# Layer 0: one run for self-attention's maxima, score products of 256 columns, and router logits formed in film's feed-forward

### Which function is being tuned?

```python
# self-attention of layer 0: 16 heads of 8, 128 positions, 32 batches
scores = jnp.einsum('bhqd,bhkd->bhqk', Q, K) / jnp.sqrt(jnp.float32(HEAD_DIM))
flow = scores - scores.transpose(0, 1, 3, 2)
w = jax.nn.softmax(flow, axis=-1)
flowed = jnp.einsum('bhqk,bhkd->bhqd', w, V)
gate = jax.nn.sigmoid(jnp.concatenate([x, flowed], axis=-1) @ Wg + bg)
y = x + gate * flowed
return layernorm(y) * gamma + beta
# end of film's cross-attention: feed-forward on xt, then a layer norm, a residual and a layer norm
h = layernorm(xt, g_ffn, b_ffn)
xt = xt + gelu(h @ W1 + b1) @ W2 + b2
x = _layernorm(x + layernorm(xt, g_norm_out, b_norm_out))
# mixture of experts of layer 0: router first, top 1 of E = 8
red = x @ w_red
wg_n = wg / jnp.maximum(jnp.linalg.norm(wg, axis=1, keepdims=True), 0.0001)
logits = red @ wg_n.T
gates = jax.nn.softmax(logits, axis=1)
idx = jnp.argmax(gates, axis=1)
```

### Which lines change?

In self-attention the score products take 256 columns each (8 matrix products per step instead of 16). The two halves of the maxima are still taken by two reductions, but there is one transpose, one copy out of the accumulator (on ScalarE; VectorE's copy is gone) and one run of 16 adding products over all four banks. Both exponentials wait for that one run, and both products of the weights with V (`attended`) now stand ahead of the transpose on TensorE. The buffers of the maxima alternate by step.

The router's work moves from the start of the expert stage into film's feed-forward. The router weights are made in its first two iterations; from group 5 on, the group that lies five behind is turned, copied by ScalarE, multiplied and copied to a buffer of the whole kernel; the last five groups follow after the last group's own products. The splitting of the second bias moves behind the choice of expert.

```diff
+        self.router_logits = sb("router_logits", [T, B, E])
...
@@ -1589,26 +1587,24 @@
 
                         at(pe, P_ready[0], n - 1)
                         at(pe, P_ready[1], n - 1)
+                    for a in range(2):
+                        for j in range(4):
+                            last = pe.matmul(scores[:, j, 2 * a * T:2 * (a + 1) * T], As[n % 2][rows(j), a, :],
+                                             Bs[n % 2][rows(j), 2 * a:2 * a + 2, :].rearrange("p c t -> p (c t)"),
+                                             start=a == 0, stop=False, skip_group_check=True)
+                    last.then_inc(s_psum, 1)
+
+                def turn_max():
+                    at(pe, max_ready, n, 2)
+                    pe.transpose(mT_ps, mpad[n % 2][:].rearrange("t j r -> t (j r)"), core.ident[:]).then_inc(mT_psum, 1)
+
+                def add_max():
+                    at(pe, mT_ready, n)
                     for c in range(4):
                         for j in range(4):
-                            last = pe.matmul(scores[:, j, c * T:(c + 1) * T], As[n % 2][rows(j), c // 2, :], Bs[n % 2][rows(j), c, :],
-                                             start=c == 0, stop=False, skip_group_check=True)
-                    last.then_inc(s_psum, 1)
-
-                def turn_max(half):
-                    at(pe, max_ready[half], n)
-                    if half:
-
-                        at(pe, mT_ready[0], n)
-                    pe.transpose(mT_ps[half], mpad[half][:].rearrange("t j r -> t (j r)"), core.ident[:]).then_inc(mT_psum[half], 1)
-
-                def add_max(half):
-                    at(pe, mT_ready[half], n)
-                    for c in range(4):
-                        for j in (2 * half, 2 * half + 1):
-                            last = pe.matmul(scores[:, j, c * T:(c + 1) * T], sel[rows(j), c, :], mT[half][rows(j), :],
+                            last = pe.matmul(scores[:, j, c * T:(c + 1) * T], sel[rows(j), c, :], mT[n % 2][rows(j), :],
                                              start=False, stop=True, skip_group_check=True)
-                    last.then_inc(added[half], 1)
+                    last.then_inc(added, 1)
 
...
-                if has(n):
-                    if n >= 3:
-
-                        at(pe, y_read, n - 3)
-                    turn_max(0)
...
                     attended(0)
-                if has(n):
-                    add_max(0)
-                    turn_max(1)
-                if has(t):
                     attended(1)
                 if has(n):
-                    add_max(1)
+                    if n >= 3:
+
+                        at(pe, y_read, n - 3)
+                    turn_max()
+                    add_max()
...
                 def exponentials(half):
                     own = slice(2 * half, 2 * half + 2)
-                    at(act, added[half], n)
+                    at(act, added, n)
                     if n >= 2:
 
...
-                if has(n):
-                    at(act, mT_psum[0], n)
-                    act.activation(mT[0][:], mT_ps[0], ACT.Copy).then_inc(mT_ready[0], 1)
...
                                    scale=rs2[u // 4 % 2][:, u % 4:u % 4 + 1]).then_inc(finished, 1)
                 if has(n):
-                    exponentials(0)
+                    at(act, mT_psum, n)
+                    if n >= 2:
+
+                        at(act, added, n - 2)
+                    act.activation(mT[n % 2][:], mT_ps, ACT.Copy).then_inc(mT_ready, 1)
                 if has(t):
                     at(act, outT_psum, t)
                     if t >= 1:
                         at(act, ho_psum, t - 1)
                     act.activation(outT[:], outT_ps.rearrange("p (a t) -> p a t", a=2), ACT.Copy).then_inc(outT_ready, 1)
+                if has(n):
+                    exponentials(0)
                 if has(n):
                     exponentials(1)
...
                     own = slice(2 * half, 2 * half + 2)
                     if half == 0:
                         at(dve, s_psum, n)
-                    if n >= 1:
-
-                        at(dve, mT_psum[half], n - 1)
-                    dve.tensor_reduce(mpad[half][:, own, 0:4], scores[:, own, :].rearrange("t j (c k) -> t j c k", k=T),
-                                      AX.X, ALU.max).then_inc(max_ready[half], 1)
+                        if n >= 2:
+
+                            at(dve, mT_psum, n - 2)
+                    dve.tensor_reduce(mpad[n % 2][:, own, 0:4], scores[:, own, :].rearrange("t j (c k) -> t j c k", k=T),
+                                      AX.X, ALU.max).then_inc(max_ready, 1)
...
-                if has(n):
-                    at(dve, mT_psum[1], n)
-                    dve.tensor_copy(mT[1][:], mT_ps[1]).then_inc(mT_ready[1], 1)
...
@@ -2466,10 +2451,7 @@
             pool.tensor_copy(lanes_b[:], lanes_of[:]).then_inc(R.tables_ready, 1)
             pool.tensor_copy(batch_b[:], batch_of[:]).then_inc(R.tables_ready, 1)
             pool.tensor_copy(numbers_b[:], numbers[:, :, 0]).then_inc(R.tables_ready, 1)
-            if first:
-                pool.wait_ge(R.wnorm_safe, 1)
-                pool.tensor_tensor(wnorm[:], wnorm[:], core.neghalf[0:16, 0:E], ALU.pow).then_inc(R.wnorm_pow, 1)
-            else:
+            if not first:
                 for half in range(2):
                     side = slice(half * B // 2, (half + 1) * B // 2)
                     pool.wait_ge(R.var_eps1, half + 1)
...
-                pe.wait_ge(R.wsq_ready, 1)
-                pe.matmul(ph[0][0:16, 0:E], core.ones[0:16, 0:16], wsq[:], start=True, stop=True).then_inc(R.wnorm_psum, 1)
 
             def turn(g):
-                if g >= 2 and first and g % 2:
-
-                    pe.wait_ge(R.xT_by_dve, (g - 1) // 2)
-                elif g >= 2:
-                    pe.wait_ge(R.xT_by_act, g // 2 if first else g - 1)
+                if g >= 2:
+                    pe.wait_ge(R.xT_by_act, g - 1)
                 for b in range(GR):
                     last = pe.transpose(tp[g % 2][:, b * T:(b + 1) * T], X[:, g * GR + b, :], core.ident[:])
                 last.then_inc(R.turned, 1)
 
-            turn(0)
-            turn(1)
-            if first:
-                pe.wait_ge(R.wgn_ready, 1)
-                pe.matmul(ph[1][:, 0:E], w_redT[:], wgn[:], start=True, stop=True).then_inc(R.router_psum, 1)
-                pe.wait_ge(R.router_ready, 1)
-            for g in range(GROUPS):
-                if first:
-                    if g % 2:
-                        pe.wait_ge(R.xT_by_dve, g // 2 + 1)
-                    else:
-                        pe.wait_ge(R.xT_by_act, g // 2 + 1)
-                else:
-                    pe.wait_ge(R.xT_by_act, g + 1)
+            def route_rows(g):
+                pe.wait_ge(R.xT_by_act, g + 1)
                 for b in range(GR):
                     last = pe.matmul(logits[:, (g * GR + b) * E:(g * GR + b + 1) * E], xT[g % 2][:, b * T:(b + 1) * T], wr[:], start=True, stop=True)
                 last.then_inc(R.logits_psum, 1)
-                if g + 2 < GROUPS:
-                    turn(g + 2)
+
+            if not first:
+                turn(0)
+                turn(1)
+                for g in range(GROUPS):
+                    route_rows(g)
+                    if g + 2 < GROUPS:
+                        turn(g + 2)
 
             pe.wait_ge(R.one_ready, 1)
...
@@ -2624,15 +2594,13 @@
                 for b in range(g * GR, (g + 1) * GR):
                     act.activation(xn[:, b, :], X[:, b, :], ACT.Identity, bias=shift1[:, b:b + 1], scale=rs1[:, b:b + 1]).then_inc(R.xn_ready, 1)
 
-            for g in range(GROUPS):
-                if first and g % 2:
-                    continue
+            for g in range(0 if first else GROUPS):
                 act.wait_ge(R.turned, g + 1)
                 if g >= 2:
 
                     act.wait_ge(R.logits_psum, g - 1)
                 act.activation(xT[g % 2][:], tp[g % 2][:], ACT.Copy).then_inc(R.xT_by_act, 1)
-                if not first and g >= GROUPS // 2:
+                if g >= GROUPS // 2:
                     act.wait_ge(R.shift1_ready, 1)
                     normed_rows(g - GROUPS // 2)
...
@@ -2703,28 +2671,7 @@
                 dve.tensor_copy(b2_parts[at_rows, :], b2_rest[at_rows, :]).then_inc(R.split, 1)
 
             given.wait(dve)
-            if first:
-
-                dve.tensor_tensor(wsq[:], wgT[:], wgT[:], ALU.mult).then_inc(R.wsq_ready, 1)
-                dve.wait_ge(R.wnorm_psum, 1)
-                dve.tensor_scalar(wnorm[:], ph[0][0:16, 0:E], 1e-8, None, ALU.max).then_inc(R.wnorm_safe, 1)
-
-                def turned(g):
-                    dve.wait_ge(R.turned, g + 1)
-                    if g >= 2:
-
-                        dve.wait_ge(R.logits_psum, g - 1)
-                    dve.tensor_copy(xT[g % 2][:], tp[g % 2][:]).then_inc(R.xT_by_dve, 1)
-
-                turned(1)
-                dve.wait_ge(R.wnorm_pow, 1)
```

(117 more changed lines are left out.)

### Where does the old version spend its time?

How to read it: one execution, slowest core, us unless ns; L and a number is a source line. 1 busy time by engine, 2 the same in 40 slices (tenths; PEclk the granted TensorE clock), 3 DMA queues, 4 the chain that set the end, 5 groups by cost and what they waited for, 6 DMA issues and landing times. The chain is left out here.

```text
span 1830.1 us, 36988 instructions; the slowest of 8 cores (1800.4 to 1830.1 us)
## 1 busy us (share of the span) xinstructions
PE 1343.5 (73%) x12508; PEld 1058.0 (58%) x12508; DVE 1192.6 (65%) x4278; ACT 840.8 (46%) x2466; POOL 807.8 (44%) x1172
## 2 busy tenths in 40 slices
PE   6989993777776745795454799757946877876868
PEld 5777772555554635694222677547944665655646
DVE  3568777999973885484998477665738554333532
ACT  3445553777763420363233678644711054222532
POOL 1589996677773741553341355535543001111100
PEclk9899996788876985797786799958976887878879
DMA  4000002220004001133000300032420030103000
GB/s 96 2 2 2 2 3 51 78 76 8 9 3 132 1 1 52 34 54 87 15 15 3 116 3 3 2 109 69 81 58 23 2 112 14 24 15 99 1 1 6
DMA packets 72570, 66.95 MB, mean 37 GB/s; under 512 B 15432, under 2 KB 65728, under 8 KB 71904
## 3 DMA queue, kind: packets, MB, share of 16 engines
q1 hardware_dynamic: 66784, 51.86, 10.4%
q0 software_dynamic: 5168, 11.87, 3.3%
q10 hardware_dynamic: 432, 0.86, 0.2%
HBM read 52.77 MB, written 11.80 MB: 35 GB/s over the span
## 5 line engine op out<-in xcount | busy, mean ns | idle before, releaser
L3843 DVE MATCH_REPLACE8 topk_W<-topk_m,topk_W 128x120 f32<-128x120 f32 x384 | 98.5, 269 | 0.0
L1769 DVE TENSOR_REDUCE L0self_mpad<-L0self_bank 128x8 f32<-128x1024 f32 x64 | 75.4, 1219 | 28.2 <-PE L0self_bank L1594 28.2
L1702 ACT ACTIVATE L0self_PT<-L0self_bank 128x1024 f32<-128x1024 f32 x64 | 65.5, 1024 | 42.7 <-PE L0self_bank L1609 42.7
L3837 DVE MAX8 topk_m<-topk_W 128x8 f32<-128x120 f32 x384 | 79.8, 271 | 0.0
L1291 ACT ACTIVATE L1x_PT<-L1x_bank,L1x_rn 120x1024 f32<-120x1024 f32 x64 | 71.2, 1112 | 14.7 <-PE L1x_bank L1197 14.7
L1609 PE MATMUL L0self_bank<-L0self_mT,L0self_sel 32*128 32x128 f32 x1024 | 75.9, 287 | 0.8 <-DVE L0self_mT L1784 0.4
L1609 PEld LDWEIGHTS L0self_bank<-L0self_mT,L0self_sel 32*128 32x128 f32 x1024 | 63.5, 190 | 14.2 <-DVE L0self_mT L1784 6.5
L3707 PE MATMUL topk_bank<-topk_diag,topk_P 128*120 128x128 f32 x256 | 44.9, 330 | 36.5 <-issue 32.9
L2487 POOL DMA_INDIRECT L0ffn_xb<-L0ffn_rows,L0ffn_source x39 | 40.7, 1044 | 49.4 <-DVE L0ffn_st L2835 20.6
L3707 PEld LDWEIGHTS topk_bank<-topk_diag,topk_P 128*120 128x120 f32 x256 | 38.1, 224 | 41.9 <-issue 41.8
L3663 POOL TENSOR_TENSOR topk_P<-topk_ex,topk_left 128x480 f32<-128x480 f32 x32 | 38.4, 1201 | 52.5 <-ACT topk_left L3765 52.5
(11 more groups left out here) (884 smaller groups left out, 4713.2 us busy)
## 6 DMA issues: line engine op xcount, KB each, us to landing
toeplitz<-s4d_kernel SPq DMA_DIRECT2D x8, 1024.0 KB, 6.0
L3experts_table<-in_L_experts SPq DMA_DIRECT2D x8, 514.5 KB, 10.1
soft_table<-in_L_experts SPq DMA_DIRECT2D x8, 514.0 KB, 11.4
L0ffn_W<-in_L_experts_w SPq DMA_DIRECT2D x1, 4096.0 KB
L1ffn_W<-in_L_experts_w SPq DMA_DIRECT2D x1, 4096.0 KB
L0ffn_finished<-L0ffn_z SPq DMA_DIRECT2D x9, 256.0 KB
L1ffn_finished<-L1ffn_z SPq DMA_DIRECT2D x9, 256.0 KB
L0ffn_rows<-X SPq DMA_DIRECT2D x1, 2048.0 KB, 6.5
```

The source lines that it names most:

```text
L1702: act.activation(PTs[n % 2][:, own], scores[:, own, :].rearrange("k j (c t) -> k j c t", t=T), ACT.Exp, scale=-scale).then_inc(P_ready[hal ...
L1769: dve.tensor_reduce(mpad[half][:, own, 0:4], scores[:, own, :].rearrange("t j (c k) -> t j c k", k=T), AX.X, ALU.max).then_inc(max_ready[h ...
L3837: dve.max(m8[n % 2][:, q, h, :], W[n % 2][:, h, :] if q else scores[:, h, :]).then_inc(R.sorted_, 1)
L3843: dve.match_replace(W[n % 2][:, h, :], m8[n % 2][:, q, h, :], W[n % 2][:, h, :] if q else scores[:, h, :], TAKEN).then_inc(R.taken, 1)
```

### How fast was the old version?

| what | value |
|---|---|
| three runs | 1818.64, 1906.01, 1842.12 us (median 1842.12) |
| profiled execution, its own time | 1831.86 us |
| span of its slowest core (core 2) | 1830.1 us |
| spans of the eight cores | 1800.4 to 1830.1 us |
| PE busy | 1343.5 us, 73% |
| DVE busy | 1192.6 us, 65% |
| ACT busy | 840.8 us, 46% |
| POOL busy | 807.8 us, 44% |
| maxima of self-attention, L1769 DVE | 64 of 1219 ns |
| exponentials of self-attention, L1702 ACT | 64 of 1024 ns |
| scores L1594 and added maxima L1609, PE | 1024 instructions each |

### What was predicted before the run?

The prediction took the kernel as a row of stages and summed two: the router's move, about -17 us, and self-attention, about +6 us less 1 or 2. Together about -11 to -12 us, giving 1828 us, range 1804 to 1850.

### Did it help?

Run time went down by 0.82%.

The changed kernel took 1817.1 us (median of 20 runs, 1796.38 to 1873.26), the kernel before, run beside it, 1832.34 us (20 runs). The ratio is 0.9918, 95% interval 0.9889 to 0.9948, or 15 us less. Disturbed runs are left out of every ratio and of every mean over several runs here, while the medians hold all runs. The profiled execution took 1805.38 us, with a span of 1803.6 us on its slowest core (core 0).

The account below looks back on a forecast made before the run.

Parts of the forecast that it names:

- within 2%: Whole kernel: the time changes by no more than 2% either way; chance 0.88.
- two terms: Whole kernel: the router's move, about -17 us, and self-attention's change, about +6 us with 1 or 2 us given back.
- second term: Self-attention: a step goes from 7.7 to 7.9 us, about +6 us over 32 steps, 1 or 2 us back at half clock.
- the router's sum: Expert stage and film: 23.65 us leave the path, about 4 us stay, three costs of 1 us each; about -17 us.
- about 4 us on for the last group: Behind film's finished rows: four transposes (1.09 us), a copy, eight product instructions and a second copy stay on the path.
- norming the router weights ahead of film's first group: Start of film's feed-forward: norming the router weights there adds 1 us.
- a stall in film's feed-forward: Film's feed-forward: a stall behind its first group adds 1 us.
- splitting the bias behind the choice of expert: Expert stage: the bias splitting, now behind the choice of expert, adds 1 us.
- Turning and copying the maxima: Self-attention step: turn and copy of the maxima takes 1.0 us after the change, about 1.0 before.
- The two exponentials in a row: Self-attention step: both exponentials take 2.05 us unhidden after the change; one took 1.02 before.
- The exchange that the prediction described: Self-attention step: the saved adding (1.16 us) and turning (0.8) are eaten by a maximum and an exponential that used to overlap.
- The feared clock loss: Self-attention: TensorE idles longer, its clock falls to half, about 1.5 us a step over 20 steps; kernel 1860 us.

### Why was the prediction right, and where a step of it was not?

The forecast was 1828 us in a range of 1804 to 1850, and 11 to 12 us less than before. Measured were 1817.1 us and 15 us less (ratio 0.9918), so time, direction and the verdict "within 2%" held. One of its two terms had the wrong sign, and two things about the hit are luck. The 1828 us does not follow from the sum: 11.5 us less than the profiled execution (1831.86 us) is 1820, and less than the median of the three runs shown (1842.12 us) it is 1831. And by the first gather of the expert stage, behind both changes, the changed kernel is 19 us ahead in both pairs of profiles, where the forecast had 11 to 12; that the timed runs gave 15 (interval 10 to 20) makes the sum look better than its second term was. "Within 2%" would have held for anything from 36 us less to 36 us more.

**The main cause is the router's opening, which left the path.** With the router's move alone the kernel took 1810.57 us against 1831.51 us (ratio 0.9901). From the start of the last finished row of X to VectorE's largest logit it was 24.6 us before and 4.7 us after, as means over eight cores, the same in both profiles of either kernel. With the logits formed in film's feed-forward but the old opening kept, the kernel was not faster (1835.2 us, ratio 1.0033, interval 0.9996 to 1.007).

**The terms of the router's sum.** Forecast were 23.65 us off and about 4 us on for the last group, 19.65 us; measured 24.6 - 4.7 = 19.9 us. Forecast was 1 us for norming the router weights ahead of film's first group; measured is 0.5 us. On core 0 VectorE starts its first sum of film 0.94 us behind the scaling of film's weights (`filmffn_w`), against 0.40 before. From the long convolution's first product to film's first statistics the middle core took 21.9 to 22.0 us in three profiles with this change, against 21.4 to 21.5 in four with the old router. The means over cores scatter more (20.9 to 22.0 with the old router), and a fourth profile with the change, the one that keeps the old opening, has 23.2 in its middle core, which nothing here explains.

Forecast was 1 us for a stall in film's feed-forward. VectorE does wait there, for the copy of the router weights, in the timeline of core 0 of the changed kernel:

```profile
582.18 0.17 DVE L4237 TENSOR_SCALAR filmffn_ve<-filmffn_mv 128x4 f32<-128x4 f32 x1
588.93 0.17 DVE L4228 COPY filmffn_wr<-filmffn_py 128x8 f32<-128x8 f32 x1 [6.59 <-PE filmffn_py L4145]
...
595.95 0.69 DVE L4253 TENSOR_TENSOR Y<-filmffn_py,FO 128x512 f32<-128x512 f32 x1 [4.00 <-PE filmffn_py L4136]
```

Of those 6.59 us, 5.3 us were a wait for GpSimd in the same place before, and VectorE waits another 4.00 us before its next sum with a product of film (1.15 us in the second profile). From film's first statistics to its last finished row it took 109.3 us in the mean of the four profiles that form the logits there, against 108.5 in the four that don't: 0.8 us.

Forecast was 1 us for splitting the bias behind the choice of expert; from the largest logit to the first gather it took 22.4 us against 20.2, so 2.2 us more. Only 0.8 of them belong to the splitting: VectorE works on it for 2.4 us, but most of that falls into a wait for TensorE's sums (1.54 us before). The other 1.4 us are a cost that was missed, the collision in the next rows.

In sum -19.9 + 0.5 + 0.8 + 2.2 = -16.4 us against the forecast -17. The stretch itself, from the end of self-attention to the first gather, took 442.5 to 443.6 us in four profiles with the old router, and 426.3 to 427.0 us in three with the change: 16.5 us less.

The missed cost, first in the timeline of core 2 of the kernel before:

```profile
688.65 1.23 POOL L2467 CAST L0ffn_batch_b<-L0ffn_batch_of 128x1248 bf16<-128x1248 f32 x1
689.82 0.25 POOL L2468 CAST L0ffn_numbers_b<-L0ffn_numbers 128x39 bf16<-128x39 f32 x1
...
712.34 0.43 DVE L2751 TENSOR_TENSOR L0ffn_lg<-L0ffn_lg,L0ffn_rank 128x256 f32<-128x256 f32 x1
```

And in that of core 0 of the changed kernel:

```profile
689.99 1.86 DVE L2700 TENSOR_TENSOR L0ffn_lg<-L0ffn_lg,L0ffn_rank 128x256 f32<-128x256 f32 x1
...
690.15 1.23 POOL L2452 CAST L0ffn_batch_b<-L0ffn_batch_of 128x1248 bf16<-128x1248 f32 x1
...
691.32 0.25 POOL L2453 CAST L0ffn_numbers_b<-L0ffn_numbers 128x39 bf16<-128x39 f32 x1
```

Before, VectorE's product took 0.43 us and came when GpSimd's casts of tables were long over. Now the casts fall into it, and it takes 1.43 us longer and ends 0.28 us behind the second of them; the casts themselves take what they took before. It is so on all 24 cores of the three profiles with the old opening gone (1.85 to 1.86 us), and on none of the other 40 (0.42 to 0.43 us). The Trainium skill, page "SBUF — State Buffer", section "Who interferes with whom", says that a VectorE instruction with two inputs in SBUF contends with a GpSimd instruction that reads SBUF. The trace agrees, with 1.86 us against 0.43. No run moved the casts away and kept the rest, so the cause is read from the overlap and not shown by an experiment.

**Self-attention, the step that failed.** The prediction put its step at 7.9 us after the change against 7.7 before, +6 us over 32 steps less 1 or 2 for steps at a lowered clock, so a loss of 4 to 5 us. Measured was a steady step of 7.69 us against 7.71, and a stage that ends about 3 us earlier: its last kept rows start at 282.1 to 285.5 us in the four profiles with the old code and at 279.8 to 280.9 in the four with the new. With self-attention's change alone the kernel took 1819.26 us against 1831.51 us, so no loss either. Three terms were mis-sized.

- Turning and copying the maxima was carried over from the row of before, 0.97 us from the end of the first reduction (181.90 + 1.21 us) to the start of the adding (184.08). In that row TensorE, which takes its work in order, still had the first half of the products with V in front of the adding (L1617), while the copy of the maxima (L1715) was done at 183.88 us. After the change both halves are done before the second reduction ends, and the same way takes 210.40 - 209.58 = 0.82 us.
- The two exponentials in a row take 1.94 us, not twice 1.02, the 2.05 us of the forecast.
- The scores take 1.15 us with 256 columns, 1.18 with 128; forecast was 1.1.

The rows of before for the first of these, timeline of core 2:

```profile
183.27 0.30 PE L1603 MATMUL L0self_bank<-ident,L0self_mpad 128*128 128x128 f32 x1
...
183.50 0.65 PE L1617 MATMUL L0self_bank<-L0self_PT,L0self_V 128*32 128x128 f32 x16
183.60 0.28 ACT L1715 ACTIVATE L0self_mT<-L0self_bank 128x128 f32<-128x128 f32 x1 [1.19 <-PE L0self_bank L1603]
```

The sum by the rows of the changed kernel is 2.35 (both maxima) + 0.82 (turn and copy) + 1.17 (add) + 0.07 + 1.94 (exponentials) + 0.14 + 1.15 (scores) + 0.05 = 7.69 us, the small terms being gaps. The exchange that the prediction described is there, a run of adding and turning against a maximum and an exponential that used to overlap. It comes out even instead of a loss. That one run of adding over four banks costs no more than a half did before (1.17 against 1.16 us) had been forecast. The Trainium skill, page "TensorE: Matmul & The Clock Gate", part 3, "Packing small matmuls", says that products in distinct row groups run at the same time; the rows agree, with twice the products in 1.17 us.

Most of the 3 us come from single steps that the steady loop does not describe: the last step's maxima start 2.3 us earlier, of which the steps from the nineteenth on hold 0.1. All these are means over the 32 cores of four profiles with the old self-attention and of four with the new. The tenth step is 1.4 us shorter (8.8 us against 10.2). VectorE waits in it for GpSimd's kept rows in both kernels (3.37 us before, 3.40 us with self-attention's change alone), but the wait falls at another place of the loop. The eleventh is 0.8 us shorter, and here the granted clock decides: at 0.81 to 0.84 it took 8.9 to 9.1 us, at 1.00 it took 8.2 us, with the old code and the new alike. With the old code 29 of 32 cores had the lowered clock in this step, with the new one 2 of 32. The sixteenth and seventeenth are together 1.4 us shorter, the thirteenth is 1.2 us longer (11.8 us against 10.6). Why these three changed was not taken apart.

The feared clock loss was priced at 1860 us. It did not come. The clock granted from the first step's maxima to the last's was 0.98 in both profiles of before and 0.99 in both of the changed kernel (means over eight cores), and from the nineteenth step on it was 1.00 on every core. TensorE is busy 5.94 us of a stretch of 7.70 us in the changed kernel and 7.26 us of one of 7.60 us before, and the clock is 1.00 in both, by the windows of these two stretches (PE, PEld, DVE, ACT, POOL busy, clock, DMA). Second profile of the kernel before, core 0:

```profile
81.00:88.60 7.60, 7.26 (x117) 5.89 (x117) 5.50 (x15) 3.87 (x9) 7.37 (x4) 1.00 0.01 2
```

The changed kernel, core 1:

```profile
79.80:87.50 7.70, 5.94 (x100) 4.73 (x101) 5.40 (x15) 3.76 (x9) 7.70 (x1) 1.00 0.01 2
```

**What stays open.** With self-attention's change alone the timed runs gave 1819.26 us against 1831.51 us, ratio 0.9937 with an interval of 0.9896 to 0.9978, while its own stage shows about 3 us (0.998, just outside). The slowest core is not to blame: the mean span of the eight cores fell by 8 us too (1803.0 us against 1811.1). With the router changed as well, self-attention's part is a difference of 3 us in that mean (1790.7 us, against 1793.6 us for the router alone, taken in different sessions). So 3 us is the better supported size, and where the other 5 us of that one comparison come from is not shown. Nor is the sum of the two changes settled by the times: the changed kernel, timed a second time, had a ratio of 0.9884 with an interval of 0.979 to 0.9978.

### What carries over to other kernels?

Look for work at the head of a stage in which the engine that limits the next part only waits, and move it into the stage before, if the engines that do the work have room there: 24.6 us became 4.7, and the price elsewhere was 3.5 us, 1.3 in the stage that took the work in and 2.2 behind it. A loop through one shared buffer is priced by its turns and not by busy time: TensorE's busy time in a stretch of that length fell from 7.26 to 5.94 us and the steady step stayed at 7.7 us, since halves that overlapped became wholes that wait. When a latency is taken from a row of before, look at what the engine had in front of it in its order there. When work moves ahead, also ask what it now runs beside.

### What did the runs show of the hardware that was not expected?

In the expert stage, 32 products in a row that wait for nothing the profile shows (they bring each row's gate share to its sorted place) take 1.7 us from the first one's start to the last one's on nearly every core. But they take 12.9 and 15.7 us on two cores in one profile of the kernel before, 4.8 and 9.2 us on two cores in one of the changed kernel, and 13.5 and 3.1 us on two with self-attention's change and scores of 128 columns. Core 2 in the two profiles of the kernel before, instructions of that tile on TensorE. The first profile, with TensorE's own idle time:

```profile
L2577 PE MATMUL L0ffn_sums<-L0ffn_marked_p,L0ffn_in_lane x32: 212/217/307, 745.1 to 758.0; 128*128 128x117 bf16 x32
...
  issue: 9.2, 11
```

The second profile:

```profile
L2577 PE MATMUL L0ffn_sums<-L0ffn_marked_p,L0ffn_in_lane x32: 213/216/218, 737.6 to 739.3; 128*128 128x117 bf16 x32
```

Half of the products are no longer than otherwise (median 217 ns against 216, though 256 ns on the other of the two cores), and the time is lost between them, where the profile shows nothing that TensorE waits for. VectorE waits behind them for 18.2 us instead of 6.8. It strikes a few cores of some executions of either kernel, and the time of a run is that of its slowest core. In the first profile of before, core 2 was both the slowest (1830.1 us against a mean of 1813.9) and one of the two; from the first gather to the last normed row these two took 108.0 and 112.0 us, the other six 94.4 to 99.9. What it is, no run here shows; a difference of 10 us between the slowest cores of two single profiles should not be explained before it is looked for.
